# The FP4 feed-forward layer cut into slot jobs of the two attention loops

**Profiler page.** One profiled execution on the slowest core, in us unless ns is written; L12 is line 12 of the kernel. 1 busy time (PEld: TensorE's weight loads), 2 busy tenths in 40 slices (PEclk: granted clock), 3 DMA queues, 4 the chain that ended last, 5 costly groups with the idle time before them and its releaser, 6 DMA issues.

```text
span 2017.7 us, 66915 instructions
## 1 busy us (share of the span) xinstructions
PE 1660.8 (82%) x28905; PEld 921.2 (46%) x28905; DVE 1397.0 (69%) x3285; ACT 1187.9 (59%) x2117; POOL 254.7 (13%) x229
## 2 busy tenths in 40 slices
PE   2889999997564578888888888888889898989677
PEld 1133333332343145555555555555555555555445
DVE  7788888883475665858686867676767675767824
ACT  2057777776312165767666767676766666766542
POOL 1000000000000301212121212120202020202111
PEclk8579999998776589999999999999999899999889
DMA  6022102000002543333333433343243333342001
GB/s 151 16 49 77 37 3 49 2 2 2 14 0 64 117 110 70 88 71 106 85 90 67 114 66 95 66 110 80 71 95 87 96 79 83 70 120 52 5 2 32
DMA packets 152205, 130.83 MB, mean 65 GB/s; under 512 B 65014, under 2 KB 147382, under 8 KB 149894
## 3 DMA queue, kind: packets, MB, share of 16 engines
q1 hardware_dynamic: 134629, 125.75, 25.7%
q10 hardware_dynamic: 17280, 0.79, 0.6%
HBM read 79.25 MB, written 45.88 MB: 62 GB/s over the span
## 4 chain that ended last, share of the span: by engine, by line
PE 54%; DVE 21%; ACT 11%; issue 7%; DMA 6%; POOL 1%; SPq 1%; ACTq 0%; POOLq 0%; DVEq 0%
PE pB L605 12%; PE pO L620 12%; PE pA L590 9%; ACT PB L722 5%; DVE mx L854 5%; PE pG L561 5%; PE pG L571 5%; DMA emr<-sce 3%; PE pG L511 2%; DMA QS<-scq 2%; DVE bst L427 2%; ACT VD L682 2%; ACT HT L637 2%; PE pG L538 1%; PE pG L525 1%
## 5 line engine op out<-in xcount | busy, mean ns | idle before, releaser
L722 ACT ACTIVATE PB<-pB 128x512 f32<-128x512 f32 (+1 forms) x1496 | 836.7, 593 | 478.2 <-PE pB L605 456.8
L854 DVE TENSOR_REDUCE mx<-pA 128x1 f32<-128x512 f32 (+3 forms) x1000 | 636.7, 670 | 146.5 <-PE pA L590 145.5
L605 PE MATMUL pB<-QS,KS 85*32 85x256 bf16 (+3 forms) x11264 | 600.1, 285 | 73.2 <-ACT PB L722 44.5
L590 PE MATMUL pA<-KS,QS 82*32 82x256 bf16 (+2 forms) x8384 | 545.3, 313 | 95.7 <-DMA QS<-scq 48.7
L620 PE MATMUL pO<-PB,VD 128*32 128x128 f32 (+3 forms) x5632 | 459.2, 400 | 5.0 <-issue 3.1
L605 PEld LDWEIGHTS pB<-QS,KS 85*32 85x32 bf16 x11264 | 262.7, 97 | 363.7 <-ACT PB L722 250.9
L590 PEld LDWEIGHTS pA<-KS,QS 82*32 82x32 bf16 x8384 | 203.3, 98 | 319.5 <-DVE mx L854 108.3
L854 DVE TENSOR_REDUCE mxb<-pA 128x1 f32<-128x512 f32 x304 | 207.2, 681 | 9.4 <-PE pA L590 9.4
L450 POOL TENSOR_TENSOR rstd<-vareps,mhalf 128x4 f32<-128x4 f32 x68 | 69.2, 1018 | 1115.7 <-DVE vareps L436 1114.7
L620 PEld LDWEIGHTS pO<-PB,VD 128*32 128x32 f32 x5632 | 160.9, 112 | 32.4 <-issue 5.9
L561 PE MATMUL pG<-HT,wL 128*128 128x512 f32 x192 | 100.4, 650 | 27.4 <-ACT HT L637 25.1
(11 more groups left out here) (160 smaller groups left out, 1517.8 us busy)
## 6 DMA issues: line engine op xcount, KB each, us to landing
scq<-PQ SPq DMA_DIRECT2D x84, 384.0 KB, 3.5
QS<-scq SPq DMA_DIRECT2D x56, 576.0 KB
KS<-sck SPq DMA_DIRECT2D x84, 384.0 KB
sck<-PK SPq DMA_DIRECT2D x28, 384.0 KB, 5.6
wL<-in_wL SPq DMA_DIRECT2D x6, 576.0 KB, 4.9
QS<-mt SPq DMA_DIRECT2D x168, 8.0 KB, 2.1
rE<-in_rE SPq DMA_DIRECT2D x7, 256.0 KB, 12.2
emr<-sce SPq DMA_DIRECT2D x96, 4.0 KB, 1.7
```

The lines of the kernel that those rows point to most:

```text
L590: ins = pe.matmul(pA[QT * hd:QT * (hd + 1), a.a_bank(half, n), at:at + width], QS[0:R_A, r // NR, head, r % NR * QT:(r % NR + 1) * QT], ro ...
L605: ins = pe.matmul(pB[32 * i:32 * (i + 1), a.b_bank(h, v), at:at + width], KS[0:R_B, head, k0:k0 + 32], allowed(QS[0:R_B, x, head, :], 3, k ...
L722: act.activation(PB[:, pos_, 0:st.cols], pB[:, a.b_bank(h, v), 0:st.cols], ACT.Exp).then_inc(a.b_exped, 1)
L854: v.tensor_reduce(dst[:, gs[0]:gs[-1] + 1, tl[0]:tl[-1] + 1:step], pA[:, a.a_bank(half, n), 0:len(gs) * len(tl) * st.width] .rearrange("p ...
```

**Starting point.**

| | us |
| --- | --- |
| median of 3 runs | 2010.36 (2009.47 to 2013.61) |
| the profiled execution's own time | 2019.47 |
| span of that execution | 2017.7 |
| busy PE (TensorE) | 1660.8 (82%) |
| busy DVE (VectorE) | 1397.0 (69%) |
| busy ACT (ScalarE) | 1187.9 (59%) |
| busy POOL (GpSimd) | 254.7 (13%) |

**Reference program.**

```python
# x: (2, 1024, 128); 16 heads of 8; B = 2 batches
x = x + attention(layernorm(x))                  # dense softmax attention
x = x + fp4_ffn(layernorm(x))                    # the layer that is changed
x = x + encoder(layernorm(x))                    # 6 layers, masked attention + FFN 512
x = x + relu_ffn(layernorm(x))                   # 128 -> 512 -> 128

def fp4_quant_dequant(x):                        # blocks of 16 along the last dim
    scale = jnp.maximum(max(abs(xb)) / 6.0, 1e-12)
    return GRID[searchsorted(MID, abs(xb / scale))] * sign(xb) * scale

def fp4_linear(x, w):
    return einsum('bsk,nk->bsn', fp4_quant_dequant(x), fp4_quant_dequant(w))

def fp4_ffn(x):                                  # 128 -> 352 -> 128
    h = silu(fp4_linear(x, w_gate)) * fp4_linear(x, w_up)
    return fp4_linear(h, w_down)

# encoder: h = layernorm(x) + pos_encoding, then 6 layers
```

**Change tried.** Every step of the FP4 layer becomes a job with a slot (names that begin with `g`), batch by batch. Batch 0's rows are normalised and quantised within the dense half 1, and the rest of its layer lies in the drain, which grows from 87 to 119 slots (the slots behind 87 hold only batch 1's second row chunk). Batch 1's layer has slots in the encoder's half -1 (the setup period) from slot 13 on and in the first 30 slots of encoder half 0. The activations are quantised two tiles at a time (704 wide) and not four (1408). Batch 1's gate and up have one pair of PSUM banks; batch 0's have two pairs. Quantised weights are transposed right after the dense loop's setup, into SBUF of their own. The positions get another place and are loaded earlier, as are the first encoder weights; the mask rows and the late weights wait for other events. The code behind the last encoder layer is kept.

```diff
         self.period, self.lead = (82, 36) if sparse else (256, 74)
+        self.fp4 = 1 if sparse else 0
         self.jobs = SPARSE_JOBS if sparse else DENSE_JOBS
-        self.end = max(at for t in self.jobs.values() for at, _ in t) - self.period + 1
+        self.end = max(at - (self.period if self.fp4_own(name) else 0)
+                       for t in self.jobs.values() for at, name in t) - self.period + 1
...
             if at % self.period == u:
                 h = self.owner(half, at)
-                if h is not None:
+                if h is not None and (h.off == self.fp4 or not self.fp4_own(name)):
                     out.append((h, name))
         return out
+
+    def fp4_own(self, name):
+
+        return name[0] == "g" and name[1] not in "lnr"
...
 SPARSE_JOBS = {
+    "pe": [(-82, "gh5"), (83, "vm0"), (84, "vm1"), (90, "ot0"), (90, "vm2"), (-72, "gd2"), (-151, "gx0"),
+         (97, "vm3"), (-67, "gh6"), (-63, "gh7"), (-59, "gd3"), (106, "ot1"), (108, "ot2"), (111, "aht0"),
+         (113, "wo0"), (119, "ft0"), (119, "hid00"), (119, "hid01"), (119, "hid02"), (119, "hid03"),
+         (120, "ot3"), (120, "out0a"), (120, "out0b"), (121, "aht1"), (125, "wo1"), (-39, "ht0"),
+         (-35, "qk00"), (-34, "qk01"), (-116, "gx1"), (131, "ft1"), (131, "hid10"), (131, "hid11"),
+         (131, "hid12"), (131, "hid13"), (132, "out1a"), (132, "out1b"), (-113, "gg0"), (-31, "v0"),
+         (-27, "ht1"), (-26, "qk10"), (-25, "qk11"), (-104, "gg1"), (-102, "gg2"), (-101, "gg3"),
+         (-99, "gh0"), (-97, "gg4"), (-96, "gh1"), (-94, "gd0"), (-11, "v1"), (-92, "gg5"), (-91, "gh2"),
+         (-90, "gg6"), (-87, "gh3"), (-87, "gg7"), (-86, "gd1"), (-83, "gh4")],
+    "act": [(83, "ew3"), (85, "em0"), (88, "em1"), (88, "em2"), (90, "er3"), (97, "em3"), (-66, "gs7"),
+          (-61, "gh4"), (-142, "gx0"), (106, "oev2"), (-55, "gh5"), (111, "aht0"), (-50, "gh6"),
+          (-49, "gh7"), (119, "oev3"), (119, "ft0"), (119, "hid00"), (119, "hid01"), (119, "hid02"),
+          (119, "hid03"), (122, "aht1"), (-37, "ht0"), (-117, "gx1"), (-35, "qk00"), (-34, "qk01"),
+          (-116, "gs0"), (131, "ft1"), (131, "hid10"), (131, "hid11"), (131, "hid12"), (131, "hid13"),
+          (-29, "v0"), (-28, "ht1"), (-27, "qk10"), (-27, "qk11"), (-108, "gs1"), (-108, "gs2"),
+          (-108, "gs3"), (-106, "gh0"), (-106, "gs4"), (-104, "gh1"), (-103, "gs5"), (64, "oev0"),
+          (-98, "gh2"), (-97, "gs6"), (-97, "gh3"), (69, "ew2"), (-10, "v1"), (77, "oev1"), (81, "er2")],
+    "dve": [(-80, "gm7"), (-80, "gd1"), (86, "vm0"), (-75, "gq30"), (-74, "gq31"), (90, "vm1"), (92, "on0"),
+          (-70, "gd2"), (96, "vm2"), (100, "vm3"), (106, "on1"), (108, "on2"), (109, "div0"), (-54, "gd3"),
+          (-53, "ge0"), (113, "res0"), (115, "norm0"), (116, "on3"), (117, "div1"), (-45, "bqs0"),
           (120, "out0"), (123, "last0"), (124, "res1"), (125, "norm1"), (-37, "split00"), (-36, "split01"),
+          (132, "out1"), (-30, "v0"), (134, "last1"), (-108, "gm0"), (-25, "split10"), (-25, "split11"),
+          (-104, "gm1"), (-103, "gq00"), (-102, "gm2"), (-101, "gq01"), (-100, "gm3"), (-99, "gq10"),
+          (-98, "gm4"), (-96, "gq11"), (-96, "gm5"), (-95, "gd0"), (-13, "v1"), (-88, "gq20"), (-87, "gm6"),
+          (-87, "gq21")],
 }
 DENSE_JOBS = {
+    "pe": [(513, "gx0"), (513, "gx1"), (515, "gg0"), (515, "gg1"), (516, "gg2"), (271, "ot2"), (275, "aht0"),
+         (277, "wo0"), (539, "gg3"), (540, "gh0"), (541, "gg4"), (545, "gh1"), (547, "gg5"), (-220, "ht0"),
+         (548, "gd0"), (549, "gh2"), (549, "gg6"), (550, "gh3"), (-216, "ht1"), (557, "gg7"),
+         (-210, "qk00"), (558, "gd1"), (-208, "qk01"), (561, "gh4"), (565, "gh5"), (-200, "qk10"),
+         (569, "gd2"), (-198, "qk11"), (573, "gh6"), (577, "gh7"), (-190, "v0"), (580, "gd3"), (-186, "v1"),
+         (337, "ot3"), (339, "aht1"), (341, "wo1"), (143, "ot0"), (207, "ot1")],
+    "act": [(512, "gx0"), (513, "gx1"), (515, "gs0"), (515, "gs1"), (269, "oev2"), (272, "on2"), (276, "aht0"),
+          (539, "gs2"), (539, "gs3"), (541, "gh0"), (545, "gh1"), (547, "gs4"), (-219, "ht0"), (549, "gs5"),
+          (549, "gh2"), (-215, "ht1"), (553, "gh3"), (556, "gs6"), (556, "gs7"), (-209, "qk00"),
+          (-207, "qk01"), (563, "gh4"), (565, "gh5"), (-199, "qk10"), (-197, "qk11"), (573, "gh6"),
+          (577, "gh7"), (-188, "v0"), (-184, "v1"), (333, "oev3"), (337, "on3"), (340, "aht1"),
+          (141, "oev0"), (144, "on0"), (205, "oev1"), (208, "on1")],
+    "dve": [(512, "gm0"), (518, "gm1"), (521, "gq00"), (522, "gq01"), (273, "div0"), (278, "res0"),
+          (537, "gm2"), (537, "gm3"), (538, "gq10"), (538, "gq11"), (540, "gm4"), (545, "gd0"), (289, "gl0"),
+          (545, "gm5"), (547, "gq20"), (552, "gq21"), (299, "gn0"), (555, "gd1"), (558, "gm6"), (559, "gm7"),
+          (560, "gq30"), (561, "gq31"), (-206, "split00"), (307, "gr00"), (-204, "split01"), (564, "gd2"),
+          (314, "gr01"), (-196, "split10"), (-194, "split11"), (-189, "v0"), (-185, "v1"), (585, "gd3"),
+          (591, "ge0"), (337, "div1"), (340, "res1"), (346, "gl1"), (349, "gn1"), (357, "gr10"),
+          (374, "gr11")],
 }
...
-        pos = HT[:, NB * D:2 * NB * D].rearrange("p (t d) -> p t d", d=D)
...
+        pos = wL[:, D:D + NB * D].rearrange("p (t d) -> p t d", d=D)
+        wgu = sb("wgu", [P, 2 * FF0])
+        wd = sb("wd", [P, 3 * D])
...
                 if a.sparse and half.b == 0 and name == "qk00":
                     wait_early(pe, half)
+                    if half.off == 0:
+                        pe.wait_ge(A0.res, NC)
...
                     st = a.b[v]
                     x = st.k % 2
+                    if v == 0 and h.off == 0:
+                        if a.sparse:
+                            pe.wait_ge(dn_added, B * FU)
+                        else:
+                            pe.wait_ge(wt_ready, 4)
                     if v == 0 or a.b[v - 1].k != st.k:
...
+        def quantise_scale(v, x, scr):
+            t, _, sc, rs = scr
+            link(v, v.tensor_reduce(sc, blocks(x), AX.X, ALU.max, apply_absolute_value=True))
+            link(v, v.tensor_scalar(sc, sc, 1.0 / 6.0, 1e-12, ALU.mult, ALU.max))
+            link(v, v.reciprocal(rs, sc))
+            link(v, v.tensor_scalar(rs, rs, 1.0 - 2.0 ** -22, None, ALU.mult))
+            link(v, v.tensor_tensor(blocks(t), blocks(x), wide(rs), ALU.mult))
+        def quantise_round(v, x, scr):
+            t, big, sc, _ = scr
+            link(v, v.tensor_scalar(big.bitcast(I32), t.bitcast(I32), 0x7f800000, None, ALU.bitwise_and))
+            link(v, v.tensor_scalar(big, big, 1.0, 1.5 * 2.0 ** 22, ALU.max, ALU.mult))
+            link(v, v.tensor_tensor(t, t, big, ALU.add))
+            link(v, v.tensor_tensor(t, t, big, ALU.subtract))
+            link(v, v.tensor_tensor(blocks(x), blocks(t), wide(sc), ALU.mult))
 
...
+        hid = [FFw[:, UW * i:UW * (i + 1)] for i in range(2)]
+        silu = [[FFw[:, 2 * UW:2 * UW + FF0], x32[:, 1, 0:FF0]],
+                [PBw[:, 4 * CH + FF0 * i:4 * CH + FF0 * (i + 1)] for i in range(2)]]
+        hidt = [ON[:, b * NB:(b + 1) * NB, :, :].rearrange("p t h w -> p (t h w)") for b in range(B)]
+        fp4_scr = [[PQf, PKf, x32[:, 0, 0:CH // 2], x32[:, 0, CH // 2:CH]],
+                   [PBw[:, 0:2 * CH], PBw[:, 2 * CH:4 * CH], PBw[:, 6 * CH:6 * CH + CH // 2], PBw[:, 6 * CH + CH // 2:7 * CH]]]
+        row_scr = [HB[:, TC * x:TC * (x + 1), :].rearrange("p t d -> p (t d)") for x in range(CB)] +             [em[:, b, 0:2, :].rearrange("p t h -> p (t h)") for b in range(B)]
+        def scratch(b, n):
+            t, big, sc, rs = fp4_scr[b]
+            return t[:, 0:n], big[:, 0:n], sc[:, 0:n // QB], rs[:, 0:n // QB]
+        gate_up = [[(pA[:, 0, :], pA[:, 1, :]), (pA[:, 2, :], pG[:, 0, :])], [(pB[:, 0, :], pB[:, 1, :])]]
+        turn = [pG[:, 1, :], pO[:, 0, :]]
...
+        def pe_weights(pe):
+            for i, (bank, at) in enumerate(((pB[:, 0, :], 0), (pB[:, 1, :], 3 * P))):
+                for k in range(3):
+                    ins = pe.transpose(bank[:, k * P:k * P + WK[k]], wn[0:WK[k], at + k * P:at + (k + 1) * P],
+                                       ident[0:WK[k], 0:WK[k]])
+                ins.then_inc(wt_filled, 1)
+            for k in range(3):
+                ins = pe.transpose(pO[0:WK[k], 0, k * P:(k + 1) * P], wn[:, 6 * P + k * P:6 * P + k * P + WK[k]],
+                                   ident[:, :])
+            ins.then_inc(wt_filled, 1)
+        def act_weights(act):
+            for i in range(2):
+                act.wait_ge(wt_filled, i + 1)
+                act.activation(wgu[:, i * FF0:(i + 1) * FF0], pB[:, i, 0:FF0], ACT.Identity).then_inc(wt_ready, 1)
+            act.wait_ge(wt_filled, 3)
+            act.activation(wd[:, 0:2 * P], pO[:, 0, 0:2 * P], ACT.Identity).then_inc(wt_ready, 1)
+            act.activation(wd[0:WK[2], 2 * P:3 * P], pO[0:WK[2], 0, 2 * P:3 * P], ACT.Identity).then_inc(wt_ready, 1)
```

(234 more changed lines are left out.)

133 lines of the change are left out of this document (9 added, 124 removed), and 22 rows, old and new, of tables (DENSE_JOBS, SPARSE_JOBS).

**Effect.** New time over old: 0.9672, so faster.

| | before | changed |
| --- | --- | --- |
| median | 2009.91 us (2009.08 to 2013.61, 4 runs) | 1944.57 us (1941.63 to 1945.35, 4 runs) |
| ratio | | 0.9672, interval 0.9656 to 0.9689 |
| span of the profiled execution | 2017.7 us | 1943.6 us |

The medians differ by 65.3 us, the profiled spans by 74.1 us. The stages tell which to believe. From the third floor operation of the encoder's row maxima (one for each of its 48 score units) up to the 36th, the two traces stay 62 to 66 us apart; the last 8 us or so come behind 1600 us. The profiled execution of the kernel before took 2019.47 us, some 9 us more than its median, so these 8 us are not put down to the change, which is over once encoder half 0 has run.

The account below looks back on a forecast made before the run. Bounds: the dense drain's TensorE and ScalarE, then a serial stretch from 523 to 676 us where nothing overlaps. -113 + 8 + 17 + 9 + 12 + 7 - 4 = -64 us gave 1946 us, range 1922 to 1972 us.

Parts of the forecast that it names:

- The saving of the stretch: Last dense residual to first encoder scores: projections' 40 us remain instead of 153 us, at most 113 us saved.
- the rows of batch 1: Between dense attention and encoder: batch 1's second row chunk costs +9 us.
- the shared VectorE: Encoder's first projections: batch 1's layer shares VectorE with the encoder's splits, +12 us.
- the overlapped stretch: Batch 1's layer beside the encoder's first projections: some 50 to 55 us, not 40.
- The dense half 1: Batch 0's rows quantised where VectorE is already busy: about 18 us of work in lumps, +8 us.
- The drain: End of dense attention, taking batch 0's layer: TensorE work, VectorE lumps and ScalarE table switches, put at +17 us.
- nearly free in the drain: Drain of the dense attention: VectorE was taken as 8.92 us busy of 52.
- Encoder half 0: Start of the encoder: end of batch 1's layer, a last quantisation and the second input norm, +7 us.
- the earlier loads: Loads made earlier, set against the cost in encoder half 0: -4 us.
- The way to the other side: Drain and encoder half 0 stall for the quantising chain: another 70 us back, 2016 us; chance of slower 0.03.
- The sum: Whole kernel: -113 + 8 + 17 + 9 + 12 + 7 - 4 = -64 us.

**Why the prediction was right, and which step missed.**

Forecast were 1946 us, in a range of 1922 to 1972 us; measured were 1944.57 us, against 2009.91 us before.

**The main cause.** The kernel is faster because the FP4 layer no longer stands alone. The FP4 layer of both batches had stood alone between the dense attention and the encoder, with the encoder's first projections and their way through DRAM behind it. From the last dense residual (VectorE's last step of the dense attention) to the first encoder scores the kernel before took 154.2 us and the changed one takes 64.5 us, 89.8 us less. Both halves of the move were taken back singly. With batch 0's layer put behind the drain again, that stretch was 45.1 us longer; with batch 1's layer put ahead of the projections again, 42.2 us longer. Together this is 87.3 of the 89.8 us; no run took back both at once, so that the two simply add is not shown. Over half of what batch 1's part brings is a wait that it covers: before, TensorE stood idle 23.24 us for the first queries out of DRAM scratch; with batch 1's layer ahead of the projections it stood idle 22.3 us again; in the changed kernel the same transfers run while VectorE quantises, and the first scores wait for VectorE instead. Moving only the loads of positions and late weights in the kernel before brought about 6 us, and left that idle time at 22.8 us.

**The saving of the stretch.** The prediction took 113 us off and gave back 9 us for the rows of batch 1 and 12 us for the shared VectorE, -92 us in all. Measured: -89.8 us. The second row chunk of batch 1 was put at +9 us and took 13.4 us, so this term was 4 us too small; the overlapped stretch behind it took 51 us, forecast at 50 to 55 us. The step held within 3 us.

**The dense half 1.** The last dense half, in which batch 0's rows are now quantised, was put at +8 us for about 18 us of VectorE work; it is +9.7 us for 14.3 us of it. TensorE's waits for VectorE's score reductions rose from 1.7 to 9.2 us, as the prediction argued: VectorE had little room (148.0 us busy of 174 before). No run undid this alone; that these waits are the cause is read from the trace.

**The drain: the step that missed.** The drain, the tail of the dense attention in which batch 0's layer now lies, was put at +17 us. The prediction named 22 us of TensorE work, over 26 us of VectorE work in lumps, and "13 us on a ScalarE that has 17 us to spare", and did not say which of them sets the length. The drain grew by 12.7 us. ScalarE and VectorE were not it: without the ten table loads, 12.8 us of ScalarE's time, the drain was 2.0 us shorter; with VectorE relieved of 17 us it stayed at 80 us. The layer's price there is 19.5 us, the difference to the same kernel with batch 0's layer taken out of the drain (60.6 us), and TensorE has 22.1 us more to do (67.4 for 45.3 us). The added matmuls went onto the drain nearly one for one: TensorE, 75% busy without them, was idle in short waits, 15.3 us without the layer and 12.7 us with it, that hardly absorbed any. The last link, that TensorE sets the length, rests on these counts and on having cleared the other two engines one at a time; no run changed TensorE's work alone.

The growth was 12.7 us and not 19.5 us because the drain of the kernel before was itself 6.8 us longer than that of the kernel with the layer taken out, for the same 484 matmuls. Two things in it went away with the change. VectorE had begun the old drain with 13.9 us of normalising and quantising batch 0's rows, and TensorE waited 2.04 us behind that. And in that wait TensorE's granted clock fell to 1.2 GHz for 13.6 us; with a second fall at the drain's end that makes some 17 us at the lower level (mean grant 0.87, for 0.98 with the layer taken out); the 4.7 us that are left are put down to it. The prediction called VectorE nearly free in the drain, 8.92 us busy of 52, but read this from 463 us on; over the whole drain it was 17.7 us, and in the first 15 us of it VectorE was hardly ever idle. It saw neither the lump nor the clock. So the layer was priced 2.5 us too low, and 6.8 us that the old drain gave back were left out.

By the Trainium skill, page "PSUM — Partial Sum Buffer", section "Engine vs sequencer instructions", matmuls start and complete in program order. The drain fits that, with idle time down by only 2.6 us for 22.1 us of added matmuls, but no run here tests the order by itself.

**Encoder half 0.** Net +3 us were forecast, for the layer's end in it, less the earlier loads; it is +4.9 us up to VectorE's third row-maximum step of the half. This held in size. The largest piece is one wait of TensorE, 11.7 us, while VectorE does batch 1's input norm, which in the kernel before lay beside the way through DRAM; what made up for most of it was not taken apart.

**The way to the other side.** The prediction's strongest way to be wrong was that engines stall in order for the whole quantising chain, another 70 us. That did not come: TensorE's waits for the layer's data in the drain are single ones of 1 us or less, and behind the drain, but for 8.7 us for batch 1's second row chunk, of 1.9 us or less up to the first encoder scores.

**The sum.** Forecast -64 us, measured -62.6 us at the third row-maximum step of encoder half 0 and -65.3 us in the medians. That it is so close is in part luck: the drain came out 4.3 us below its forecast, the three other steps 1.7, 2.2 and 1.9 us above theirs.

**What to carry to other kernels.**

Before a serial stage is moved under another, ask what else stands idle behind it: half of what the overlap of batch 1's layer brought was a 22 us wait for a trip through DRAM, which shows in no engine's busy time. As a first price of a filled stage take the work added to its busiest engine, one for one (here 19.5 us for 22.1 us), and not the free share of the others. Read the stage to be filled from its very start, as a lump of other work may lie there. When a stage's length is compared between two traces, look at the granted clock of both, and do not trust a number because it fits exactly: ten table loads of 1.28 us fitted a growth of 12.7 us, and removing them gave 2.0 us; 13.6 us at half the clock fitted the 6.8 us by which the old drain was longer, and 2.1 us of these were a wait.

**What the runs showed of the hardware.**

A change of ScalarE's table costs 1.28 us and hardly anything around it: in the changed kernel the exponentials before end at 468.23 us, the load runs from 468.25 to 469.53 us, and the silu starts at 469.54 us. The rows (start, us, engine, line, operation):

```profile
467.12 1.11 ACT L772 ACTIVATE PB<-pB 128x512 f32<-128x512 f32 x2
468.25 1.28 ACT L1246 ACT_TABLE_LOAD   x1
469.54 0.46 ACT L1246 ACTIVATE FF<-pA 128x352 f32<-128x352 f32 x1
```

The Trainium skill, page "ScalarE: Activation LUTs", section "What ACT_TABLE_LOAD costs", gives 2.66 us for a switch, 1.38 us of it for a drain; the load's 1283 ns agree with the trace, the drain does not show in it, and the measurement decides.

The clock that TensorE gets need not follow from what it does at that moment. The kernel before and the same kernel with its loads moved ran the same matmuls in the drain. In both the grant fell from 1.00 to 0.50 within the same 2.04 us wait of TensorE behind VectorE; it came back after 13.6 us in the one and after 6.8 us in the other. At the end of the drain both had a like wait of 1.81 us: the grant fell right behind it in the one and held for six more us in the other. With batch 0's layer behind the drain there was no wait over 1 us until the drain's end, TensorE was busy between 7.6 and 8.7 of 10 us from 460 to 510 us, and the grant held at 1.00. Whether the 2.04 us wait brought the fall about is not shown.

The unedited changed kernel took 1944.57 us (1941.63 to 1945.35) when first measured and 1953.73 us (1949.31 to 1959.59) when measured again, with the same landmarks up to the encoder; the kernel before differed by 1 us between the two. This was not explained.
